# Down projection of a mixture-of-experts tile as thirteen 128-column products into one PSUM region

### Which function is being tuned?

```python
x = x + conv_ref(ln_c(x), ...)          # relu linear attention, 5x5 depthwise, projection, batch norm
t = to_tokens(x)
t = t + ffn_ref(ln_t(t), W_g, w1, b1, w2, b2)

def ffn_ref(x, W_g, w1, b1, w2, b2):    # E, K, H = 8, 2, 128; hidden 512
    probs = jax.nn.softmax(jnp.einsum('bsh,he->bse', x, W_g), axis=-1)
    top_w, top_idx = jax.lax.top_k(probs, K)
    h = jax.nn.gelu(jnp.einsum('bsh,ehf->bsef', x, w1) + b1, approximate=False)
    expert_out = jnp.einsum('bsef,efh->bseh', h, w2) + b2
    sel = jnp.take_along_axis(expert_out, top_idx[..., None], axis=2)
    return jnp.einsum('bskh,bsk->bsh', sel, top_w)
```

### What does the change do?

Before, the high part of the hidden values is multiplied with 256 columns of `w2p` (high and low weights) in one product, into 256 columns of PSUM; the low part is multiplied with the high weights, 128 columns, into the second half; the two halves are scaled and added by VectorE in two operations. After, all products of 128 columns accumulate in the same 128 columns of PSUM, three per 128 hidden features and one for the bias, which now comes first, and VectorE scales once. The buffer of the scaled half and its semaphore go.

```diff
-        ypart = ar_t(C)
...
-        s_ypart, s_taken = sem("y_lo_part"), sem("y_taken")
+        s_taken = sem("y_taken")
...
                 dve.wait_ge(s_meta, t + 1)
                 dve.wait_ge(s_L2, t + 1)
-                if exists(at, -1):
-                    dve.wait_ge(s_y, t)
-                y = ps[6 + u % 2]
-                v.tensor_scalar(ypart, y[:, C:2 * C], meta[u][:, 0:1], None, ALU.mult).then_inc(s_ypart, 1)
-                dve.wait_ge(s_ypart, t + 1)
-                v.scalar_tensor_tensor(yy[u], y[:, 0:C], meta[u][:, 0:1], ypart, ALU.mult, ALU.add).then_inc(s_y, 1)
+                v.tensor_scalar(yy[u], ps[6 + u % 2][:, 0:C], meta[u][:, 0:1], None, ALU.mult).then_inc(s_y, 1)
...
-                y = ps[6 + b]
+                y = ps[6 + b][:, 0:C]
+                mm_(y, selh[:, bass.ds(e * P, P)], bs[:, F:F + C], start=True, stop=False)
                 for f in range(FB):
                     at, a = e * (FB * 2 * C) + f * 2 * C, slice(f * P, (f + 1) * P)
-                    if f:
-                        mm_(y[:, C:2 * C], hl[b][:, a], w2p[:, bass.ds(at, C)], start=False, stop=False)
-                    ins = mm_(y[:, 0:2 * C], hh[b][:, a], w2p[:, bass.ds(at, 2 * C)], start=f == 0, stop=f == FB - 1)
-                    if f == 0:
-                        mm_(y[:, 0:C], selh[:, bass.ds(e * P, P)], bs[:, F:F + C], start=False, stop=False)
-                        mm_(y[:, C:2 * C], hl[b][:, a], w2p[:, bass.ds(at, C)], start=False, stop=False)
+                    mm_(y, hh[b][:, a], w2p[:, bass.ds(at, C)], start=False, stop=False)
+                    mm_(y, hh[b][:, a], w2p[:, bass.ds(at + C, C)], start=False, stop=False)
+                    ins = mm_(y, hl[b][:, a], w2p[:, bass.ds(at, C)], start=False, stop=f == FB - 1)
                 ins.then_inc(s_L2, 1)
```

### What does the profiler show before the change?

The page is one execution under the profiler, slowest core; times in us unless marked ns, Lnnn a source line. Parts: engine busy times, 40 slices in busy tenths (PEclk is TensorE's granted clock), DMA queues, the critical chain, the costliest instruction groups (busy, mean ns, idle before and its releaser), DMA issues.

```text
span 292.9 us, 6002 instructions
## 1 busy us (share of the span) xinstructions
PE 201.1 (69%) x1860; PEld 174.0 (59%) x1861; DVE 205.8 (70%) x568; ACT 126.3 (43%) x253; POOL 161.7 (55%) x190
## 2 busy tenths in 40 slices
PE   0669999279962996969775000497989798797042
PEld 0326979179962986966553000396879698696020
DVE  3999999996999966287987900158387587867132
ACT  2453193310603025543887500286477586675000
POOL 3499304990999803500377777107466656756331
PEclk9989999869995899979977555589799999999755
DMA  6600402332002102400011144346646655641193
GB/s 197 251 0 1 157 6 74 94 132 64 1 0 72 44 30 74 135 0 2 19 53 47 55 127 163 112 156 215 200 128 215 203 186 160 215 156 45 51 298 110
DMA packets 25381, 31.11 MB, mean 106 GB/s; under 512 B 3568, under 2 KB 16008, under 8 KB 25232
## 3 DMA queue, kind: packets, MB, share of 16 engines
q1 hardware_dynamic: 20832, 24.05, 25.3%
q0 software_dynamic: 2272, 4.69, 5.1%
q10 hardware_dynamic: 2256, 2.10, 2.4%
HBM read 13.87 MB, written 6.73 MB: 70 GB/s over the span
## 4 chain that ended last, share of the span: by engine, by line
PE 39%; DVE 32%; issue 11%; DMA 6%; POOL 5%; ACT 4%; ACTq 1%; SPq 0%; DVEq 0%; POOLq 0%
PE ps L1014 13%; PE ps L1061 10%; PE ps L1254 5%; POOL expert_rows L455 5%; DVE ar_u L721 4%; DMA ar_qf<-rank_rows 3%; DVE ar_t L316 3%; PE ps L1253 2%; PE ps L1223 2%; PE ps L1088 2%; DVE bpart L810 1%; DMA ar_ln<-in_x_tok 1%; PE ps L1101 1%; DVE ar_ln L745 1%; DVE ar_ln L735 1%
## 5 line engine op out<-in xcount | busy, mean ns | idle before, releaser
L316 POOL TENSOR_TENSOR ar_t<-bandf,pwt 128x640 f32<-128x640 f32 (+1 forms) x48 | 53.2, 1144 | 15.7 <-DMA bandf<-in_band 8.2
L468 POOL DMA_INDIRECT rank_rows<-ar_t x39 | 42.0, 1077 | 35.6 <-DVE ar_t L987 23.5
L1061 PEld LDWEIGHTS ps<-ar_x,ar_t 128*128 128x128 f32 x480 | 55.7, 194 | 1.0 <-issue 0.9
L1061 PE MATMUL ps<-ar_x,ar_t 128*128 128x128 f32 (+2 forms) x480 | 56.1, 277 | 0.0
L455 POOL DMA_INDIRECT expert_rows<-ar_t,rt x32 | 31.0, 970 | 27.5 <-ACT ar_t L601 18.9
L1014 PE MATMUL ps<-ar_ln 128*128 128x128 f16 x468 | 41.9, 228 | 0.4 <-issue 0.4
L967 DVE SCALAR_TENSOR_TENSOR ar_t<-ar_t 128x512 f16<-128x512 f32 x39 | 27.0, 693 | 20.5 <-ACT ar_t L493 20.5
L1014 PEld LDWEIGHTS ps<-ar_ln 128*128 128x128 f16 x468 | 36.1, 103 | 1.9 <-issue 1.3
L1254 PE MATMUL ps<-w2p,ar_t 128*128 x156 | 34.8, 277 | 1.5 <-DVE ar_t L987 1.5
L1014 PE MATMUL ps<-selh,bs 128*128 x156 | 35.5, 228 | 0.0
L1223 PE MATMUL ps<-cst,ar_t 128*128 128x128 f32 x39 | 12.0, 307 | 32.4 <-DMA ar_t<-expert_rows 24.3
(11 more groups left out here) (147 smaller groups left out, 431.3 us busy)
## 6 DMA issues: line engine op xcount, KB each, us to landing
ar_ln<-w1p SPq DMA_DIRECT2D x39, 256.0 KB, 2.4
wst<-in_w SPq DMA_DIRECT2D x16, 256.0 KB, 2.9
ar_t<-expert_rows SPq DMA_DIRECT2D x39, 65.0 KB
bandf<-in_band SPq DMA_DIRECT2D x3, 640.0 KB, 7.2
ar_ln<-in_x_tok SPq DMA_DIRECT2D x4, 256.0 KB, 4.3
ar_u<-in_x_ch ACTq DMA_DIRECT2D x1, 1024.0 KB, 4.9
ar_qf<-rank_rows SPq DMA_DIRECT2D x4, 256.0 KB, 5.6
ar_qf<-rank_rows ACTq DMA_DIRECT2D x4, 256.0 KB, 6.3
```

Source lines behind the costliest of these rows:

```text
L316: ins = engine.tensor_tensor(out[:, o, g0:g1], band, w.unsqueeze(2).unsqueeze(3).broadcast_to(shape), ALU.mult)
L468: pool.indirect_dma_start(back_d, bass.IndirectOffsetOnAxis(ap=meta[u][:, 1:2].bitcast(U32), axis=0), yy[u], None).then_inc(s_ysc[u], 16)
L1061: ins = mm_(out[:, :, y0:y1], th[h % 2][:, at:at + P], xpv[ty][:, :, g, y0 + dy:y1 + dy], start=dy == 2, stop=dy == 1)
```

### What were the times without the change?

| | us |
|---|---|
| time, median of 3 runs | 297.41 |
| lowest and highest | 296.88, 297.98 |
| span of the profiled execution, first to last instruction | 292.9 |
| TensorE matmuls busy in it | 201.1 (69%) |
| VectorE busy | 205.8 (70%) |
| ScalarE busy | 126.3 (43%) |
| GpSimd busy | 161.7 (55%) |
| mean granted TensorE clock | 0.853 |

### What happened to the run time?

Run time went up by 1.6%.

The changed kernel is slower: 301.80 us median (300.48 to 303.31, 4 runs) against 297.47 us (296.88 to 297.98, 4 runs), ratio 1.0155 with a 95% interval of 1.0107 to 1.0204. Forecast were 297.9 us and at most 301.5 us.

The account below looks back on a forecast made before the run. The prediction took TensorE to bound the steady part of the expert tiles, with VectorE only keeping up. Its terms, +0.4 (products) + 0.5 (boundaries) - 0.4 (end) = +0.5 us, gave 297.9 us, range 296.0 to 301.5.

Parts of the forecast that it names:

- TensorE's array time hardly changes: Down products: columns stay 1,664, thirteen products take 0.72 us against 0.71 us, about +0.4 us over 39 tiles.
- the steady part is bounded by the array: Steady part of the 39 expert tiles: TensorE bounds them, tiles 1.72 us apart; VectorE only keeps up.
- The way to the other side that was named: Down products: TensorE's sequencer adds 25 ns for each of four more, 3.9 us, to 301.3 us; slower had chance 0.25.
- the boundary of a pass grows: Five pass boundaries: idle time of 2.16 us may grow by perhaps 0.1 us at each, +0.5 us.
- the dropped scaling comes to nothing in the loop: Loop: VectorE loses one scaling and its hand-over, 0.37 us, which only becomes idle time there.
- the scatter of the last tiles: Kernel's end: the last tile but two's result comes 0.37 us earlier, so GpSimd's scatter starts earlier, -0.4 us.

### Why was the prediction wrong?

The main cause of the measured outcome: with the change, TensorE's sequencer, which works through the instructions in order and hands them to the array, has to form eight register addresses per tile for the down weights instead of four, at 124 ns each, and so becomes as slow as the array it feeds or slower (1.72 to 1.88 us per tile, 1.78 us in the mean, against 1.74 us). It is no longer ahead when a pass of the loop ends, and the array stands idle longer while it takes the branch and loads the next experts' numbers. The number that shows it: the changed kernel takes 300.95 us, and with one product in three given a constant address, so that four steps are left, and thirteen products and one scaling kept, 296.04 us on the same chip, 4.9 us less. The other way round, the kernel before with its nine products but eight addresses went from 296.49 to 302.75 us.

Where the time goes is best read between the changed kernel and the one with four addresses, which have the same products and the same scaling. From the start of the 4th to that of the 39th transpose their traces take 76.5 and 72.0 us. Of the 4.5 us, 2.6 us are at the five pass boundaries, 0.5 us each, though the loads in them were 0.4 us shorter in the changed kernel, and 1.8 us are one more stretch at half clock, behind the first boundary; only some 0.2 us are left for all other tiles. The lost lead costs more than the slower pace within a pass.

Point by point:

- That TensorE's array time hardly changes was right. The columns are the same 1,664, and thirteen products with four address steps mostly run tile after tile at 1.73 to 1.74 us against 1.72 us, so 39 x 0.015 = 0.6 us where 0.4 us was forecast. Of the Trainium skill, "TensorE: Matmul & The Clock Gate", section "Wait — 56ns, not 53.3ns?", gives 128 columns at full clock a start-to-start of 55.6 ns, of which about 2.5 ns are per product and not per column; the starts in the trace, 0.05 to 0.06 us apart, agree as far as their rounding lets one see.
- The step that failed is the one ahead of it: that the steady part is bounded by the array, so that columns alone price the change. It was true before, when four steps left the sequencer some 1.78 - 4 x 0.124 = 1.28 us of work in a 1.72 us tile (an estimate from the measured steps). The trace before agrees: some 0.45 us of each such tile the sequencer stood waiting for VectorE's scaled result, which leaves 1.27 us. It held no longer with eight. The change was costed by columns and by products, and not by addresses that differ.
- The way to the other side that was named, a sequencer that can't feed the added products because their addresses are in registers, to 301.3 us, is what happened, but it was not the likeliest case given, and its price of 25 ns for each product was a guess whose total came close by chance. The real price on the sequencer is 124 ns per fresh address and nothing that shows per product. It is seen in two places: tiles in the loop at 1.76 to 1.84 us where the sequencer leads, 1.74 us where it doesn't, and the longer boundaries.
- That the boundary of a pass grows had the right sign and the wrong size: +0.1 us at each was forecast, and the five distances over a boundary grew by 1.3 us together (17.44 to 18.76 us), unevenly, from nothing at the first to 0.6 us at the third. About 0.2 us of that are the loads in them, longer by so much in sum, which doesn't go with the number of steps: the long ones in the loop took 1.97 and 2.15 us before, 2.33 us both times in the changed kernel, but 1.97 and 2.05 us with nine products and eight addresses. The other 1.1 us, 0.2 us each, are the sequencer's. The forecast took the idle time there for unexplained and its growth for one of columns queued behind the branch. At a boundary the sequencer takes the branch and loads the next experts' numbers, 2.0 to 2.4 us long when that is slow and 0.6 us when it is quick; the array bridges that only by as much as the sequencer was ahead. It took the branch 0.06 to 0.18 us ahead of the array's last product of a pass in the kernel before, 0.01 to 0.07 us in the changed kernel, and 0.61 to 0.66 us with the change and four addresses.
- A term was missing altogether: the clock. Behind one longer idle time, 2.72 us, the granted clock fell to 0.50, that is 1.2 GHz, in the changed kernel's third boundary, and the two tile distances behind it were 2.34 and 2.98 us; behind its fourth boundary, at full clock, they were 1.96 and 1.75 us, so 1.6 us more. The changed kernel had two such stretches in the loop against one before. Which idle time brings one can't be told from a few traces: at that boundary the clock fell behind 1.84 us of idle time in the kernel with four addresses, and it stayed full behind 2.16 us in the kernel before. The four traces with eight addresses have two or three such stretches and the four others none or one, so they seem to go with the address steps, but how is not shown. The mean clock of whole executions doesn't show it: it is 0.850 in median for the changed kernel and for the one with four addresses alike, over eight runs of each. So of the 4.0 us that the stage between the 4th and the 39th transpose grew in the first pair of traces (72.5 to 76.5 us), 1.3 us are boundaries, 1.6 us one more stretch at half clock, and the remaining 1.1 us the slower pace of tiles, of which some 0.45 us (30 tile distances at 0.015 us, an estimate) belong to the thirteen products and stand with four addresses too.
- That the dropped scaling comes to nothing in the loop was wrong in mechanism and nearly right in worth. With one scaling and all else as before, the kernel took 296.67 us against 296.49 us, no difference. But the sequencer waits for VectorE's scaling before it may go on with a down projection, and with one scaling less it took the branch 0.45 to 0.57 us ahead of the last product instead of 0.06 to 0.18 us: earlier by the 0.37 us of the scaling and its hand-over, about. Where the sequencer leads, that counts: with eight addresses and both scalings the kernel took 304.09 us and the stage 80.1 us, with eight addresses and one scaling 301.80 us and 76.5 us. So the dropped scaling most likely hid part of the loss; these two kernels also differ in whether the products go to one PSUM region or two, which no run takes apart at eight addresses.
- At the end, 0.4 us gain was forecast for the scatter of the last tiles. From the last transpose to the last scatter the trace has 10.75 us instead of 11.07 us, 0.3 us less; the last tile's products, which took 0.63 us before from the first to the last start and take 1.08 us after, gave part of it back. With one scaling and the nine products of before that stretch is 10.37 us.

What stays open: the times differ by 4.3 us and the stage by 4.0 us at its middle less 0.3 us at its end, from one trace of each; traces vary by more than the rest, and I don't explain it. Why the load of the experts' numbers alternates between 0.6 us and some 2 us or more, before and after alike, was not tried.

### What carries over to other kernels?

In a loop whose operand addresses hang on a register, count for each tile the addresses that differ, beside the columns, and compare the sum with the array's time; a wide product that covers two neighbouring blocks with one address is cheaper for the sequencer than two narrow ones, though it costs the array nearly the same. To see it in a trace, look at work that the change didn't touch: when the unchanged products of a stage also spread out at full clock, look whether the engine is being fed. Operations taken from an engine that doesn't lead may still shorten a sequencer's wait and so the gap at a loop's branch.

### What did the runs show of the hardware?

- Register steps of TensorE's sequencer recorded at 46 ns each follow at 124 ns, with one or with two products between them, so the product after a step that was reused costs the sequencer nothing that shows.
- Loading eight experts' numbers into registers on TensorE's sequencer took 0.59 to 1.01 us in some passes of the loop and 1.97 to 2.51 us in the others.
- A 128-column product and its weight load sustain 0.06 us start to start at full clock, also when thirteen in a row add into the same 128 columns of PSUM.
